# A linear layer with 32 quantized adapters: all weights in 16 units of 64 rows, four groups of adapters in the partitions

**Profiler page.** One profiled execution on the slowest core, in us unless ns is written; L12 is line 12 of the kernel. 1 busy time (PEld: TensorE's weight loads), 2 busy tenths in 40 slices (PEclk: granted clock), 3 DMA queues, 4 the chain that ended last, 5 costly groups with the idle time before them and its releaser, 6 DMA issues.

```text
span 391.7 us, 3126 instructions
## 1 busy us (share of the span) xinstructions
PE 316.2 (81%) x1180; PEld 171.4 (44%) x1180; DVE 310.5 (79%) x176; ACT 63.4 (16%) x91; POOL 14.6 (4%) x26
## 2 busy tenths in 40 slices
PE   0983000689979997999799988999799999999994
PEld 0862000634465444644374437444644443443431
DVE  0009989998999899998999899989899899999001
ACT  1672000011102110202020112011011121121200
POOL 3000010001000100010000100010000100000000
PEclk9998555579986999599959996899779999999999
DMA  7999999999999999999999999999999999999913
GB/s 261 421 393 420 422 422 421 422 422 418 424 418 425 418 422 422 421 422 420 421 422 422 422 420 423 419 421 417 409 410 410 410 409 410 410 408 417 419 68 107
DMA packets 30736, 155.58 MB, mean 397 GB/s; under 512 B 4961, under 2 KB 7009, under 8 KB 17538
## 3 DMA queue, kind: packets, MB, share of 16 engines
q1 hardware_dynamic: 30016, 154.68, 96.6%
q10 hardware_dynamic: 706, 0.71, 0.5%
HBM read 146.99 MB, written 8.39 MB: 397 GB/s over the span
## 4 chain that ended last, share of the span: by engine, by line
DMA 53%; PE 26%; DVE 14%; SPq 3%; ACT 2%; issue 1%; DVEq 0%
DMA ring<-_itok_Bx4096x_dram 53%; PE acc L386 14%; DVE W L266 14%; PE acc L368 8%; SPq L170 3%; PE turn L349 2%; PE turn L343 2%; PE acc L359 1%; ACT WT L450 1%; ACT yT L455 1%; SPq L181 0%; DVE y L309 0%; DVEq L265 0%; DVEq L252 0%
## 5 line engine op out<-in xcount | busy, mean ns | idle before, releaser
L266 DVE SCALAR_TENSOR_TENSOR W<-ring,coef,W 128x2048 f32<-128x2048 int32 x90 | 211.6, 2352 | 19.8 <-DMA ring<-_itok_Bx4096x_dram 9.9
L368 PE MATMUL acc<-xT,WT 128*128 128x512 f32 x384 | 180.5, 628 | 3.1 <-ACT WT L450 3.1
L368 PEld LDWEIGHTS acc<-xT,WT 128*128 128x128 f32 x384 | 76.1, 203 | 96.1 <-issue 92.4
L343 PE MATMUL turn<-fold,W 128*128 128x64 f32 x192 | 37.1, 383 | 52.2 <-DVE W L266 52.2
L295 DVE SCALAR_TENSOR_TENSOR W<-ring,coef,W 128x1024 f32<-128x1024 int32 x56 | 68.8, 1281 | 2.3 <-DMA ring<-_itok_Bx4096x_dram 1.5
L343 PEld LDWEIGHTS turn<-fold,W 128*128 128x128 f32 x192 | 36.0, 293 | 53.4 <-issue 39.3
L386 PE MATMUL acc<-xT,WT 128*64 128x512 f32 x256 | 55.8, 594 | 1.9 <-ACT WT L450 1.9
L455 ACT ACTIVATE yT<-acc,b_col 128x512 f32<-128x512 f32 x32 | 22.0, 687 | 213.5 <-PE acc L368 161.6
L386 PEld LDWEIGHTS acc<-xT,WT 128*64 128x64 f32 x256 | 18.0, 137 | 36.8 <-issue 34.3
L320 PE MATMUL turn<-ident,y 128*128 128x128 f32 x128 | 18.3, 306 | 12.2 <-DMA y<-in_x_dram 11.1
L450 ACT ACTIVATE WT<-turn,zp_sum 128x1024 f32<-128x1024 f32 (+1 forms) x9 | 8.7, 971 | 91.7 <-PE turn L343 87.9
(11 more groups left out here) (26 smaller groups left out, 25.1 us busy)
## 6 DMA issues: line engine op xcount, KB each, us to landing
ring<-_itok_Bx4096x_dram SPq DMA_DIRECT2D x254, 512.0 KB, 9.4
y<-in_x_dram SPq DMA_DIRECT2D x4, 2048.0 KB, 15.9
out_dram<-y SPq DMA_DIRECT2D x1, 7168.0 KB, 24.0
stage<-in_L_cond_weight_dram SPq DMA_DIRECT2D x7, 512.0 KB, 10.0
ring<-_itok_Bx4096x_dram SPq DMA_DIRECT2D x4, 256.0 KB, 6.9
out_dram<-y SPq DMA_DIRECT2D x2, 512.0 KB, 3.8
stage<-in_L_cond_weight_dram ACTq DMA_DIRECT2D x1, 512.0 KB, 21.6
WT<-in_itok_Bx_dram ACTq DMA_DIRECT2D x1, 128.0 KB
```

The source lines that it names most:

```text
L266: nc.vector.scalar_tensor_tensor(out=part, in0=ring[:, t % RING, :], scalar=coef2[:, i:i + 1], in1=part if i else stage[:, :], op0=ALU.mul ...
L343: mm = nc.tensor.matmul(turn[:, u % 2, at:at + H], W[:, u % 2, j * IN + k * P:j * IN + (k + 1) * P], fold[:, :], start=True, stop=True)
L368: mm = nc.tensor.matmul(acc[:, q, :], WT[:, u % 2, k, :], xT[:, k, q * BANK:(q + 1) * BANK], start=(k == 0), stop=(k == KT - 1))
```

**Old kernel.**

| | before |
|---|---|
| time, median of 3 | 393.21 us |
| profiled execution: time / span | 393.54 / 391.7 us |
| mean granted TensorE clock | 0.872 |
| busy: PE / DVE / ACT | 316.2 / 310.5 / 63.4 us |
| moved by DMA | 155.58 MB, mean 397 GB/s |
| chain that ended last, by engine | DMA 53%, PE 26%, DVE 14%, SyncE's queue 3% |

**Task.**

```python
def _L0_cond_ref(x, weight, bias, scale, wq, wscale, wzp, bq, bscale, bzp):
    dW = jnp.einsum('i,ijk->jk', scale * wscale, wq.astype(f32)) + jnp.dot(scale, wzp.astype(f32))
    W = weight + dW
    db = jnp.einsum('i,ij->j', scale * bscale, bq.astype(f32)) + jnp.dot(scale, bzp.astype(f32))
    b = bias + db
    return jnp.einsum('bsi,oi->bso', x, W) + b

x = x + _L0_cond_ref(...)   # x: 32 x 64 x 1024 f32; wq: 32 x 1024 x 1024 int32; weight: 1024 x 1024 f32
```

**Change tried.** All rows are taken in 16 units of 64. A tile is one adapter from each of four groups of eight, 32 partitions a group, with two rows (8 KB) of a matrix on a partition; one transfer fills it, where two did. A unit has eight tiles, summed by one operation of 128x2048 each. `fold` now adds four groups, and a turn has 16 matmuls of 32 columns. Every product runs on two column groups. The product of both banks is followed by the first transpose back, the next unit's turn, and the second transpose back. The bias rows move from WT to the second buffer of W and are made after the fourth tile. The two alternating partial sums, the last tiles of half size and the last conversion in two parts are gone.

```diff
-    units = [(n * P, P) for n in range(WHOLE)] + [(n * P + h * H, H) for n in range(WHOLE, NB) for h in range(2)]
...
+    NF = N // F
+    UNITS = OUT // H
...
-        WT = sb("WT", [P, 2, KT, P])
+        WT = sb("WT", [P, 2, KT, H])
...
+            for t in range(UNITS * NF):
+                u, i = t // NF, t % NF
                 if t >= RING:
-                    sp.wait_ge(summed, tile_used[t - RING])
-                load_tile(t)
...
+                    sp.wait_ge(summed, t - RING + 1)
+                sp.dma_start(ring[:, t % RING, :],
+                             wq[i:N:NF, u * H:(u + 1) * H, :].rearrange("a (c r) k -> a c (r k)", r=2)
+                             ).then_inc(tile_loaded[t % RING], 16)
...
+            nc.vector.reduce_sum(fold[:, :], ident[:, :].rearrange("p (a c) -> p c a", a=F),
+                                 axis=AX.X).then_inc(setup, 1)
...
+                if i == 0:
+                    dve.wait_ge(resid_added, 2 * (u + 1))
...
+                    if u >= 2:
+
+                        dve.wait_ge(w_turned, u - 1)
+                if t == RING - 1:
+                    bias_rows()
+                dve.wait_ge(tile_loaded[t % RING], 16 * (t // RING + 1))
+                if i:
+                    dve.wait_ge(summed, t)
+                nc.vector.scalar_tensor_tensor(
+                    out=part, in0=ring[:, t % RING, :], scalar=coef_f[:, i:i + 1],
+                    in1=part if i else stage[:, :], op0=ALU.mult, op1=ALU.add).then_inc(summed, 1)
...
             def turn_w(u):
-                pe.wait_ge(summed, unit_whole[u])
+
+                pe.wait_ge(summed, (u + 1) * NF)
                 if u >= 2:
                     pe.wait_ge(WT_ready, u - 1)
                 for k in range(KT):
...
+                    for r in range(2):
+                        at = (2 * k + r) * G
+                        mm = nc.tensor.matmul(turn[:, u % 2, at:at + G],
+                                              W[:, u % 2, r * IN + k * P:r * IN + (k + 1) * P], fold[:, :],
+                                              start=True, stop=True)
                 mm.then_inc(w_turned, 1)
...
+            turn_w(0)
+            pe.wait_ge(b_taken, 1)
+            for u in range(UNITS):
+
+                pe.wait_ge(WT_ready, u + 1)
                 for b in range(PAIRS):
...
+                    if u >= 2:
+                        pe.wait_ge(banks_free, (u - 2) * PAIRS + b + 1)
                     for k in range(KT):
                         for h in range(2):
                             at = (2 * b + h) * BANK
...
+                            mm = nc.tensor.matmul(acc[h * H:(h + 1) * H, bank(u, b), :], WT[:, u % 2, k, :],
                                                   xT[:, k, at:at + BANK], start=(k == 0), stop=(k == KT - 1))
                     mm.then_inc(bank_done, 1)
...
+                turn_back(u, 0)
+                if u + 1 < UNITS:
                     turn_w(u + 1)
...
+                turn_back(u, 1)
...
             take_w(0)
...
+            for u in range(UNITS):
                 take_product(u, 0)
                 take_product(u, 1)
...
+                if u + 1 < UNITS:
                     take_result(u, 0)
...
+                    take_w(u + 1)
                     take_result(u, 1)
```

More of the change, by code:

```diff
@@ L13 @@
 H = P // 2
+F = 4
+G = P // F
 BANK = 512
@@ L27, in cond_linear_residual @@
     SLOT = 2 * IN
-    HALF = N // 2
-    WHOLE = NB - 2
+    NF = N // F
+    UNITS = OUT // H
     PAIRS = Q // 2
-    assert Q == 4 and N % 8 == 0 and TT % X_TILE == 0 and WHOLE > 2 and WHOLE % 2 == 0
-    units = [(n * P, P) for n in range(WHOLE)] + [(n * P + h * H, H) for n in range(WHOLE, NB) for h in range(2)]
[L37 to L61, removed]
+    assert Q == 4 and N % F == 0 and TT % X_TILE == 0 and NF > RING and H == 2 * G
     x_rows = x.rearrange("b s k -> (b s) k").rearrange("(p t) k -> p t k", t=TT)
@@ L81, in cond_linear_residual @@
         ident = sb("ident", [P, P])
-        pick = sb("pick", [P, 2, H])
-        fold = sb("fold", [P, H])
-        half = sb("half", [P, 2])
+        fold = sb("fold", [P, G])
         scale_all = sb("scale_all", [P, N])
@@ L88, in cond_linear_residual @@
         coef = sb("coef", [P, N])
-        coef2 = sb("coef2", [P, HALF])
+        coef_f = sb("coef_f", [P, NF])
         zp_terms = sb("zp_terms", [P, N])
@@ L128, in cond_linear_residual @@
         block = ctx.enter_context(nc.Block())
-        bias_rows = WT[0:N + 1, :, :, :].rearrange("p s j o -> p (s j o)")
-        b_rows = bias_rows[:, 0:OUT]
-        bq_rows = bias_rows[0:N, OUT:2 * OUT].bitcast(I32)
+        b_rows = W[0:N + 1, 1, 0:OUT]
+        bq_rows = W[0:N, 1, OUT:2 * OUT].bitcast(I32)
         def y_bank(u, b):
[L137 to L140, removed]
+            return y[:, 2 * b * QT:2 * (b + 1) * QT, u * H:(u + 1) * H].rearrange("p (h t) o -> p t h o", h=2)
@@ L142, in bank, with paired_rows @@
         def bank(u, b):
-            return b if whole(u) else (u - WHOLE) % 2 * PAIRS + b
+            return u % 2 * PAIRS + b
         def as_bank(u, b):
-            if whole(u):
-                return acc[:, bank(u, b), :].rearrange("p (t o) -> p t o", o=P)
             return acc[:, bank(u, b), :].rearrange("p (t h o) -> p t h o", h=2, o=H)
[L150 to L156, removed]
+        def paired_rows(rows):
+            return rows.rearrange("(c r) k -> c (r k)", r=2)
@@ L158, in _ @@
         @block.sync
         def _(sp):
[L160 to L178, removed]
             for i in range(TT // X_TILE):
@@ L182, in _ @@
                              ).then_inc(x_loaded[i], 16)
-            for t, (u, i, _) in enumerate(tiles):
+            for t in range(UNITS * NF):
+                u, i = t // NF, t % NF
                 if t >= RING:
-                    sp.wait_ge(summed, tile_used[t - RING])
-                load_tile(t)
[L187 to L193, removed]
+                    sp.wait_ge(summed, t - RING + 1)
+                sp.dma_start(ring[:, t % RING, :],
+                             wq[i:N:NF, u * H:(u + 1) * H, :].rearrange("a (c r) k -> a c (r k)", r=2)
+                             ).then_inc(tile_loaded[t % RING], 16)
+                if i == RING and u + 1 < UNITS:
+                    sp.wait_ge(summed, u * NF + 1)
+                    sp.dma_start(stage[0:G, :], paired_rows(weight[(u + 1) * H:(u + 2) * H, :])
+                                 ).then_inc(stage_loaded, 16)
+            sp.wait_ge(banks_free, (UNITS - 2) * PAIRS)
             sp.dma_start(out_rows[:, :, 0:(NB - 1) * P], y[:, :, 0:(NB - 1) * P]).then_inc(stored, 16)
             for b in range(PAIRS):
-                sp.wait_ge(banks_free, banks_before(LAST) + b + 1)
+                sp.wait_ge(banks_free, (UNITS - 1) * PAIRS + b + 1)
                 sp.dma_start(out_rows[:, 2 * b * QT:2 * (b + 1) * QT, (NB - 1) * P:],
@@ L204, in _ @@
             nc.gpsimd.memset(ident[:, :], 0.0).then_inc(zeroed, 1)
-            nc.gpsimd.memset(pick[:, :, :], 0.0).then_inc(zeroed, 1)
-            pool.wait_ge(zeroed, 2)
+            pool.wait_ge(zeroed, 1)
             nc.gpsimd.affine_select(out=ident[:, :], in_=ident[:, :], compare_op=ALU.not_equal, fill=1.0,
                                     base=0, pattern=[[-1, P]], channel_multiplier=1).then_inc(ident_ready, 1)
[L209 to L213, removed]
             pool.wait_ge(ident_ready, 1)
[L215 to L224, removed]
+            for u in range(UNITS):
+                pool.wait_ge(stage_loaded, 16 * (u + 1))
+                for r in range(2):
+                    at = r * IN + u * H + r
+                    diag = stage[0:G, at:at + H - 1:2]
+                    nc.gpsimd.tensor_tensor(diag, diag, ident[0:G, 0:G], ALU.add).then_inc(resid_added, 1)
         @block.vector
         def _(dve):
-            dve.wait_ge(picked, 2)
-            nc.vector.tensor_tensor(fold[:, :], pick[:, 0, :], pick[:, 1, :], ALU.add).then_inc(setup, 1)
-            nc.vector.reduce_sum(half[:, :], pick[:, :, :], axis=AX.X).then_inc(setup, 1)
+            dve.wait_ge(ident_ready, 1)
+            nc.vector.reduce_sum(fold[:, :], ident[:, :].rearrange("p (a c) -> p c a", a=F),
+                                 axis=AX.X).then_inc(setup, 1)
             dve.wait_ge(coefs_loaded, 3 * 16)
@@ L233, in _ @@
             nc.vector.tensor_tensor(zp_terms[:, :], scale_all[:, :], zp_all[:, :], ALU.mult).then_inc(setup, 1)
-            dve.wait_ge(setup, 4)
-            nc.vector.tensor_scalar(coef2[:, :], coef[:, 0:HALF], half[:, 0:1], None, ALU.mult).then_inc(setup, 1)
+            dve.wait_ge(setup, 3)
+            for a in range(F):
+                group = slice(a * G, (a + 1) * G)
+                nc.vector.tensor_copy(coef_f[group, :], coef[group, a * NF:(a + 1) * NF]).then_inc(coef_ready, 1)
             nc.vector.reduce_sum(zp_sum[:, :], zp_terms[:, :], axis=AX.X).then_inc(setup, 1)
-            dve.wait_ge(setup, 6)
@@ L239, in _ @@
```

(135 more changed lines are left out.)

34 lines of the change are left out of this document (2 added, 32 removed).

**Estimate beforehand.** The adapter-weight stream was to set the pace: sums to 359.4 us, last turn (3.5, or 6.3 at low clock), conversion 0.8 and 20.7 gave 384.5; plus 2 to 4 for TensorE and 1.5, predicted 388 us, between 383 and 398.

**Outcome.** New time over old: 3.4461, so slower.

The changed kernel takes 1355.38 us (median of 4 runs, 1352.93 to 1359.15) against 393.29 us before; the ratio is 3.4461, interval 3.4351 to 3.4571. The profiled execution took a span of 1351.1 us at a mean granted clock of 0.612.

What follows compares the result with a forecast made beforehand.

Steps and rivals of the forecast that it cites:

- Sums: 277.2 + 4 x 20.55 = 359.4 us: End of the adapter stream: last sum at 359.4 us, from four 64-row units of 20.55 us after 277.2.
- The strongest way to the other side: Every boundary lowers TensorE's clock for turn and product: 22 us cycle, about 415 us; slower by over 1% given 0.15.
- The forecast's own terms: Sums to 359.4 us, last turn 3.5 (6.3 at low clock), conversion 0.8, then 20.7 from product's start: stated as 384.5.
- the 2 to 4 for TensorE: Added 2 to 4 us because TensorE's late, slow first turn leaves it about 4 us behind the stream.
- 1.5 for the time beside the span: Added 1.5 us for the measured time beside the profiled span.
- the first turn: TensorE's first turn, said to be late and slow at 7.1 us, leaving it about 4 us behind.
- the cycle of TensorE: TensorE per unit: 18.7 us at full clock, 20.5 to 21 if each turn slows the next product's start; stream 20.55.
- the last product's start: End of the kernel: 20.7 us from the last product's start to the end, taken from the kernel before.

**Why the prediction was wrong.**

**The main cause.** The kernel is 962 us slower because the one transfer that fills a tile names the four adapters as the outermost dimension of its source, and so gets a quarter of the DMA engines: 107 GB/s at a DMA share of 0.26 in place of about 420 at 1.0. A tile of 1 MB lands every 10.05 us in place of 2.57, and 128 x 7.48 = 957 us, nearly the whole loss. Put into the old kernel's large units, with nothing else changed, this transfer alone brought the old kernel to 1122.5 us. With eight adapters outermost in place of four the share was 0.52, the rate 209 GB/s and the time 751.2 us. With the 32 pairs of rows outermost, the same adapters, bytes and 8 KB pieces, the share was full and the time 420.5 us. The share is a mean of 16 engines, but the traces also hold the start and the duration of every packet. Counted from them:

| kernel and stretch | packets in flight at once | one packet of 8 KB, median |
|---|---|---|
| the change, 100 to 400 us | 4 in 94% of the time | 309 ns |
| eight adapters outermost, 400 to 500 us | 8 in 88% | 309 ns |
| before, 140 to 155 us | 16 or more, all the time | 312 ns |
| four transfers, each to 32 neighbouring partitions, 100 to 600 us | 16 or more in 97% | 578 ns |
| pairs of rows outermost, stage landing, 131 to 135 us | 16 or more, all the time | 579 ns |
| four transfers and stage spread, 100 to 350 us | 16 or more in 92% | 309 ns |

So the changed kernel moves four packets at a time without a break, each as fast as before, and not 16 at a time in a quarter of the time; nor do four reads 32 MB apart slow each other, since the packets are no longer than before. Which engines carry them, the trace does not say.

The Trainium skill, page DMA: Bandwidth & Descriptors, section on why a DMA increments its semaphore by 16, says that a transfer runs on the largest number of engines up to 16 that divides the slowest dimension of both its patterns. The traces agree: 4, 8 and 32 outermost gave shares of 0.26, 0.52 and 1.0, with 4, 8 and 16 packets in flight.

**The step that failed.** "The bytes are the same. Sums: 277.2 + 4 x 20.55 = 359.4 us." The forecast took 20.55 us of stream for each 64-row unit, half of what a 128-row unit took before. So it carried the rate of the old transfers, 64 partitions of one adapter each, over to a transfer of another shape without asking how that shape is dealt out to the engines. Measured, eight tiles of 10.05 us make 80.4 us a unit, and the last sum ended at 1321.6 and not at 359.4. The strongest way to the other side was sought in TensorE's clock, at 415 us; a slower transfer was not among the rivals, although no row of the kernel before shows one of the new shape.

**A second cost of the layout.** Full engines are not yet the full rate. With four transfers to a tile, each to 32 neighbouring partitions, the kernel took 595.9 to 672.0 us; in the one profiled, of 669.6, the engines were busy all the time at about 230 GB/s, and a packet took 578 ns in place of 309. With the same four transfers each to every fourth partition, and the stage (a unit's own 256 KB of weight) spread likewise, it took 398.5. In the kernel of 420.5 us only the stage went to 32 neighbouring partitions, and while it landed the whole stream fell to about 225 GB/s for four to five microseconds. With the stage spread as well it took 390.3 us.

The Trainium skill, page SBUF — State Buffer, section Door 1 on the DMA port swizzle, says that partitions 0 to 31 reach 8 of the 16 ports that transfers use, and gives about 218 GB/s as the rate that they approach. The profiled runs come near it with 225 to 230; the run of 595.9 us, at a mean of 262 GB/s, lies above it. What the runs show is the effect of neighbouring against spread partitions, not the ports.

**What was right.** With pairs of rows outermost and the stage spread, the kernel is no longer the one that was forecast, but all else of the change is in it, and it came out close: 390.3 us against 388, and faster than before by 0.8% (0.5% to 1.1%), less than the forecast 1.3%. The forecast's own terms make 384.4 us (it says 384.5) and, with the 2 to 4 for TensorE and 1.5 for the time beside the span, 388 to 390; it named the lower end. Term by term: the last sum ended at 358.8 us for the 359.4 foreseen, the first turn was slow, 7.0 us for 7.1, and the cycle of TensorE, forecast at 20.5 to 21 us if each turn lowers the clock at the start of the next product, was 20.48. With 20.5 us a unit of stream TensorE neither gains nor loses, as forecast: it never catches up its late start, and takes up the last turn 2.8 us after the last sum. The term that came out larger is the last product's start, 22.5 us before the end and not 20.7, of which 1.7 us are the product's own slow start (15.6 us for 13.9).

**One transfer to a tile in place of four** saves 8.2 us (390.3 against 398.5, with SyncE's queue 60% of the chain in the slower one). That is more than the 3.0 us by which the mended kernel beats the one before; with four transfers it is slower than before by 1.3%.

**What to carry to other kernels.**

Read a transfer by the outermost dimension of its source before counting its bytes (no run has a small one on the destination's side): here 4, 8 and 32 gave a quarter, a half and all of the engines, and swapping two letters in the pattern was worth 935 us. Then look at which partitions it writes: 32 neighbours moved at about 230 GB/s in the profiled run, every fourth of 128 at 375 to 422, and even a quarter of a megabyte of the first kind slows the stream around it. A full DMA share proves neither; look at GB/s beside the share.

**What was not expected of the hardware.**

- A long issue was a sign of the slow queue and not its cause: 9.5 us (median) for a tile's transfer on a quarter of the engines, 0.54 us for one of the same size and the same four sources on all of them. In the changed kernel the transfer of stage, which has 32 rows outermost, took 9.46 us to issue as well. With eight adapters outermost the issue took 0.60 us, although half of the engines stood idle; where between four and eight it becomes long, no run shows.
- One transfer of 256 KB to neighbouring partitions cost the stream 22.6 - 20.5 = 2.1 us a unit, though at 220 GB/s in place of 420 its own bytes need only 0.6 us more: the transfers around it run slowly as long as it lands. (22.6 us is the time from one stage to the next in the kernel of 420.5 us, GpSimd taking them up from 46.31 to 362.92, 14 units later.)
- In the kernel of 390.3 us TensorE's clock fell to the low level at the start of each product with no wait of TensorE over 0.31 us shown at that boundary from the second product on (0.57 from 345.5 to 349.5); before it stood 32 short matmuls, 3.66 us together, and four transposes. That this row of short matmuls lowers the clock is not shown: in the kernel of 420.5 us the same row, at 166.3, was followed by a product at full clock (1.00 from 170.7 to 175, 13.95 us in all).
